# A mixture-of-experts stage: 17 experts on all tokens, the other 47 on the rows routed to them

### What is the reference?

```python
E, K, G, TG, SCALE, CAP = 64, 8, 8, 4, 2.5, 256      # I = 128, the width inside an expert
scores = sigmoid(x @ gate_w.T)
# best 4 of 8 groups by the sum of their two best biased scores, then the best 8 experts in them
topk_idx = top_k(masked(scores + gate_bias), K)[1]
topk_w = take(scores, topk_idx); topk_w = topk_w / (topk_w.sum(-1) + 1e-20) * SCALE
pos = place of each (token, choice) in its expert's list, in order of tokens
valid = pos < CAP                                     # at most 256 rows for one expert
buf[e, pos] = x[token]                                # [64, 256, 256]
y = (silu(buf @ w_gate[e]) * (buf @ w_up[e])) @ w_down[e]
out[token] += y[e, pos] * topk_w * valid
```

### What was edited?

The first 17 experts (`DENSE`) are computed as before, on all tokens, in 34 units. Beside them each token's row is written by indirect DMA from GpSimd to its place in a DRAM tensor `places` (47 experts of 256 places, 258 numbers each: the row, its weight, and the index of its result). There are 64 such DMAs ("move"), of 128 rows each; rows chosen for no later expert go out of bounds and are dropped. The other 47 experts then each read their 256 places, transpose them on PE (`l_turn`), and compute in plain float32, without high and low parts, in four matmuls of 256 columns up and two down. Each result is weighted and written by two indirect DMAs to `results` (8 rows for a token), which is read back at the end, summed over the eight rows and added to `x`. `places` and `results` are blanked by DMA in the second stage. The low parts of the dense weights move from GpSimd to VectorE, `AHEAD` goes from 9 to 6, and weights are held for 15 experts and split for 5. Semaphores of several stages are shared under new names; this part of the diff is left out.

```diff
+        self.blank_rows(sp)
...
+    def blank_rows(self, sp):
+
+        g, on = self.g, Waits(sp)
+        for e in range(LATER):
+            sp.dma_start(self.places[e * CAP:(e + 1) * CAP, :], g("moe_blank")).then_inc(*self.blank.one())
+        for t in range(NT):
+            sp.dma_start(self.results[t * N:(t + 1) * N, :], g("moe_zero")).then_inc(*self.blank.one())
+        on.wait_ge(self.blank, LATER + NT)
 
     def spread(self, h, gr, to, bank, cols, bias):
...
+DENSE = 17
+LATER = EXPERTS - DENSE
+PLACES = LATER * CAP
+ROW = D + 2
+I32 = mybir.dt.int32
...
-    AHEAD = 9
-    NW = 8
-    CHOICE = 12
...
+    AHEAD = 6
+    NW = 15
+    NWP = 5
+    NX = 6
+    NY = 3
+    CHOICE = 11
...
-            self.w, self.wp = sb("w", [P, NW, 3, D]), sb("wp", [P, 2, NW, 3, D], F32R)
+            self.w, self.wp = sb("w", [P, NW, 3, D]), sb("wp", [P, 2, self.NWP, 3, D], F32R)
...
+            self.xr, self.xs = sb("xr", [P, 2, 8, ROW]), sb("xs", [P, self.NX, 2, ROW])
+            self.ys, self.sum = sb("ys", [P, self.NY, 2, D]), sb("sum", [P, 2, D])
...
+        moves = []
+        for r in range(NT // 2):
+            moves.append((("route", r), ("row", 2 * r)))
+            moves += [(("move", 2 * r, q),) for q in range(4)]
+            moves.append((("row", 2 * r + 1),))
+            moves += [(("move", 2 * r + 1, q),) for q in range(4)]
+        later = iter(moves)
         for u in range(self.AHEAD, units):
-            self.plan += [("up", u), ("down", u - self.AHEAD)]
+            self.plan += [*next(later, ()), ("up", u), *next(later, ()), ("down", u - self.AHEAD)]
+        for step in later:
+            self.plan += step
         self.plan += [("down", u) for u in range(units - self.AHEAD, units)]
+        for s in range(LATER + 2):
+            if s < LATER:
+                self.plan.append(("l_turn", s))
+            if 1 <= s <= LATER:
+                self.plan.append(("l_up", s - 1))
+            if s >= 2:
+                self.plan.append(("l_down", s - 2))
...
+        for e in range(DENSE + self.NW):
+            self.load_expert(sp, on, e)
+        for tile in range(2):
+            on.wait_ge(self.put[tile], 8 * (NT // 2))
+        for s in range(self.NX):
+            self.load_places(sp, on, s)
+        for s in range(LATER - self.NX):
+            if DENSE + self.NW + s < EXPERTS:
+                self.load_expert(sp, on, DENSE + self.NW + s)
+            self.load_places(sp, on, self.NX + s)
+        for i in range(self.NY):
+            on.wait_ge(self.ys_out[i], 2 * len(range(i, LATER, self.NY)))
+        for t in range(NT):
+            on.wait_ge(self.summed, t - 4)
+            sp.dma_start(self.yt(t), self.results[t * P * 8:(t + 1) * P * 8, :]
+                         .rearrange("(p k) d -> p (k d)", k=8)).then_inc(*self.xs_in[t % 5].one())
+
+    def load_places(self, sp, on, s):
+        i, y = s % self.NX, s % self.NY
+        on.wait_ge(self.ys_out[y], 2 * (s // self.NY - 1))
+        sp.dma_start(self.xs[:, i, :, :], self.places[s * CAP:(s + 1) * CAP, :]
+                     .rearrange("(p j) d -> p j d", j=2)).then_inc(*self.xs_in[i].one())
+
+    def load_expert(self, sp, on, e):
+        g, i = self.g, e % self.NW
+        if e >= self.NW:
+            if e - self.NW < DENSE:
                 on.wait_ge(self.w_low, e - self.NW + 1)
-            for j, src in enumerate(("moe_wg", "moe_wu")):
-                sp.dma_start(self.w[:, i, j, :].rearrange("p (k n) -> p k n", k=KC),
-                             g(src)[e].rearrange("(k p) n -> p k n", p=P)).then_inc(*self.e_in[i].one())
-            sp.dma_start(self.w[:, i, 2, :], g("moe_wd")[e]).then_inc(*self.e_in[i].one())
+            else:
+                on.wait_ge(self.l_down, e - self.NW - DENSE + 1)
+        for j, src in enumerate(("moe_wg", "moe_wu")):
+            sp.dma_start(self.w[:, i, j, :].rearrange("p (k n) -> p k n", k=KC),
+                         g(src)[e].rearrange("(k p) n -> p k n", p=P)).then_inc(*self.e_in[i].one())
+        sp.dma_start(self.w[:, i, 2, :], g("moe_wd")[e]).then_inc(*self.e_in[i].one())
+
+    def yt(self, t):
+        i = 3 * (t % 5)
+        return self.w[:, i:i + 3, :, :].rearrange("p a j d -> p (a j d)")[:, 0:8 * D]
...
+            elif kind == "move":
+                tile, par = n % 2, n // 2 % 2
+                on.wait_ge(self.routed, n // 2 + 1)
+                on.wait_ge(self.row_x, n + 1)
+                on.wait_ge(self.row_w, 2 * n + 2)
+                for k in (2 * q[0], 2 * q[0] + 1):
+                    pool.indirect_dma_start(
+                        self.places, bass.IndirectOffsetOnAxis(self.place[:, par, tile, k:k + 1], 0),
+                        self.xr[:, tile, k, :], None, bounds_check=PLACES - 1,
+                        oob_is_err=False).then_inc(*self.put[tile].one())
+            elif kind == "l_down":
+                i, y = n % self.NX, n % self.NY
+                on.wait_ge(self.l_y, n + 1)
+                for j in range(2):
+                    pool.indirect_dma_start(
+                        self.results, bass.IndirectOffsetOnAxis(self.xs[:, i, j, D + 1:D + 2].bitcast(I32), 0),
+                        self.ys[:, y, j, :], None, bounds_check=8 * N - 1,
+                        oob_is_err=False).then_inc(*self.ys_out[y].one())
 
...
-    def weights_low(self, pool, on, e):
-        i = e % self.NW
+        on.wait_ge(self.y_full, 4 * (e - self.NWP) + 4)
+        act.activation(self.wp[:, 0, ip, :, :], self.w[:, i, :, :], ACT.Copy).then_inc(*self.w_high.one())
+
+    def weights_low(self, dve, on, e):
+        i, ip = e % self.NW, e % self.NWP
         on.wait_ge(self.w_high, e + 1)
-        pool.tensor_tensor(self.wp[:, 1, i, :, :], self.w[:, i, :, :], self.wp[:, 0, i, :, :].bitcast(F32),
-                           ALU.subtract).then_inc(*self.w_low.one())
+        dve.tensor_tensor(self.wp[:, 1, ip, :, :], self.w[:, i, :, :], self.wp[:, 0, ip, :, :].bitcast(F32),
+                          ALU.subtract).then_inc(*self.w_low.one())
 
...
+            elif kind == "row":
+                tile = u % 2
+                on.wait_ge(self.put[tile], 8 * (u // 2))
+                act.activation(self.xr[:, tile, :, 0:D],
+                               self.xn[:, u:u + 1, :].to_broadcast([P, 8, D]),
+                               ACT.Copy).then_inc(*self.row_x.one())
+            elif kind == "l_turn":
+                on.wait_ge(self.l_turned, u + 1)
+                on.wait_ge(self.l_up, u - 1)
+                act.activation(self.xst[:, u % 2, :, :],
+                               self.banks[u % 2][:, :].rearrange("p (k n) -> p k n", k=KC),
+                               ACT.Copy).then_inc(*self.l_xt.one())
+            elif kind == "l_up":
+                on.wait_ge(self.l_up, u + 1)
+                on.wait_ge(self.l_h, u - 1)
+                act.activation(self.sg2[:, u % 2, :], self.banks[2 + u % 2][:, 0:CAP],
+                               ACT.Silu).then_inc(*self.l_silu.one())
 
...
+            elif kind == "l_up":
+                on.wait_ge(self.l_silu, n + 1)
+                on.wait_ge(self.l_down, n - 1)
+                dve.tensor_tensor(self.hs[:, n % 2, :], self.sg2[:, n % 2, :],
+                                  self.banks[2 + n % 2][:, CAP:2 * CAP], ALU.mult).then_inc(*self.l_h.one())
+            elif kind == "l_down":
+                y = n % self.NY
+                on.wait_ge(self.l_down, n + 1)
+                on.wait_ge(self.ys_out[y], 2 * (n // self.NY))
+                for j in range(2):
+                    done = dve.tensor_scalar(self.ys[:, y, j, :], self.banks[4 + n % 2][:, j * D:(j + 1) * D],
+                                             self.xs[:, n % self.NX, j, D:D + 1], None, ALU.mult)
+                done.then_inc(*self.l_y.one())
+        for t in range(NT):
+            on.wait_ge(self.xs_in[t % 5], len(range(t % 5, LATER, self.NX)) + t // 5 + 1)
+            dve.tensor_reduce(self.sum[:, t % 2, :].rearrange("p (d o) -> p d o", o=1),
+                              self.yt(t).rearrange("p (k d) -> p d k", k=8), AX.X,
+                              ALU.add).then_inc(*self.summed.one())
+            on.wait_ge(self.summed, t + 1)
+            dve.tensor_tensor(c.x[:, t, :], c.x[:, t, :], self.sum[:, t % 2, :],
+                              ALU.add).then_inc(*self.added.one())
 
...
+    def route(self, dve, on, r):
+
+        chain = self.chain
+        two = slice(2 * r, 2 * r + 2)
+        value = self.val[:, two, DENSE:].rearrange("p t (o e) -> p t o e", o=1).to_broadcast([P, 2, 8, LATER])
+        weight = self.wt[:, two, DENSE:].rearrange("p t (o e) -> p t o e", o=1).to_broadcast([P, 2, 8, LATER])
+        best = self.at8[:, :, :].rearrange("p t (k o) -> p t k o", o=1).to_broadcast([P, 2, 8, LATER])
+        on.wait_ge(self.cst_in, 2 * r + 2)
+        on.wait_ge(self.routed, r)
+        on.wait_ge(self.row_w, 4 * r)
+        on.wait_ge(chain, chain.n)
+        for t in range(2):
```

(188 more changed lines are left out.)

55 lines of the change are left out of this document (30 added, 25 removed).

### What did one profiled run look like?

How to read it: one execution, slowest core, us unless ns; L and a number is a source line. 1 busy time by engine, 2 the same in 40 slices (tenths; PEclk the granted TensorE clock), 3 DMA queues, 4 the chain that set the end, 5 groups by cost and what they waited for, 6 DMA issues and landing times. The chain is left out here.

```text
span 4961.9 us, 85570 instructions
## 1 busy us (share of the span) xinstructions
PE 4427.0 (89%) x31624; PEld 3025.6 (61%) x31624; DVE 3249.4 (65%) x7542; ACT 2896.0 (58%) x5798; POOL 1872.0 (38%) x1876
## 2 busy tenths in 40 slices
PE   5899998989789999999999999859999999669999
PEld 3555555547556666666676666635555555358888
DVE  5677777767565666656656666356777777575555
ACT  2666666668556666666666666426666666523332
POOL 2223222215564545445545444223222222035554
PEclk8999999989899999999999999979999999879999
DMA  5655555500110010100001000056555555011110
GB/s 138 131 103 104 104 113 102 94 24 1 56 39 6 23 45 13 54 15 26 33 14 53 16 32 6 13 126 129 108 103 104 110 109 90 12 53 49 49 48 19
DMA packets 189931, 305.60 MB, mean 62 GB/s; under 512 B 19736, under 2 KB 109752, under 8 KB 187832
## 3 DMA queue, kind: packets, MB, share of 16 engines
q1 hardware_dynamic: 189520, 300.13, 27.3%
HBM read 215.81 MB, written 73.40 MB: 58 GB/s over the span
## 5 line engine op out<-in xcount | busy, mean ns | idle before, releaser
L707 DVE TENSOR_REDUCE xa_m_part<-xa_ring 128x1 f32<-128x512 f32 x2048 | 1319.1, 686 | 506.3 <-PE xa_ring L856 491.0
L633 ACT ACTIVATE xa_ex<-xa_sc 128x1024 f32<-128x1024 f32 x1024 | 991.6, 1022 | 114.2 <-PE xa_sc L844 99.0
L856 PE MATMUL xa_ring<-xa_ks,xa_q_base 48*128 48x512 f32 x2048 | 517.8, 498 | 185.6 <-DVE xa_m_part L707 129.4
L870 PE MATMUL xa_pv<-xa_ex,xa_vs 128*17 128x256 f32 x8192 | 547.8, 385 | 1.3 <-issue 1.3
L856 PEld LDWEIGHTS xa_ring<-xa_ks,xa_q_base 48*128 48x128 f32 x2048 | 201.4, 185 | 517.2 <-DVE xa_m_part L707 432.9
L1036 ACT ACTIVATE lt_p<-lt_bank,lt_stat,lt_rq 128x128 f32<-128x128 f32 (+1 forms) x768 | 365.6, 482 | 215.4 <-DVE lt_stat L1006 210.1
L1570 POOL TENSOR_TENSOR lt_r_qk<-lt_r_qk,lt_t_rot 128x512 f32<-128x512 f32 x192 | 243.2, 1267 | 611.1 <-DVE lt_t_rot L1686 606.1
L844 PE MATMUL xa_sc<-xa_q_base,xa_ks 50*128 50x256 f32 x4096 | 423.0, 302 | 26.4 <-ACT xa_k L605 5.2
L844 PEld LDWEIGHTS xa_sc<-xa_q_base,xa_ks 50*128 50x128 f32 x4096 | 346.8, 187 | 117.5 <-ACT xa_vs L620 24.1
L1023 POOL TENSOR_SCALAR lt_p<-lt_p,lt_stat 128x192 f32<-128x192 f32 x384 | 335.0, 876 | 197.8 <-DVE lt_stat L1013 197.8
L2412 PE MATMUL moe_bank<-moe_xp,moe_wp 128*128 128x512 f32 x1536 | 373.3, 392 | 5.9 <-POOL moe_wp L2240 4.2
(11 more groups left out here) (281 smaller groups left out, 8755.1 us busy)
## 6 DMA issues: line engine op xcount, KB each, us to landing
xa_ks<-keys SPq DMA_DIRECT2D x384, 256.0 KB, 9.1
keys<-xa_kp SPq DMA_DIRECT2D x128, 512.0 KB, 3.8
xa_cx<-in_ctx_t SPq DMA_DIRECT2D x64, 512.0 KB, 4.9
lt_wqk<-in_lt_wqkv SPq DMA_DIRECT2D x6, 2048.0 KB, 8.4
lt_w<-in_lt_w SPq DMA_DIRECT2D x6, 1536.0 KB, 6.2
xa_q_base<-xa_m_rows SPq DMA_DIRECT2D x512, 2.0 KB
moe_w<-in_moe_wg SPq DMA_DIRECT2D x64, 128.0 KB, 2.2
moe_w<-in_moe_wu SPq DMA_DIRECT2D x64, 128.0 KB, 2.3
```

What stands on the lines that cost most here:

```text
L633: act.activation(x.ex[:, n % x.NE, :, :], x.sc[n % 2][:, :, :], ACT.Exp).then_inc(*x.ex_done.one())
L707: dve.tensor_reduce(x.m_part[:, i % 2, qt, h, ch:ch + 1], x.bank(n + odd), AX.X, ALU.max).then_inc(*x.dve_out.one())
L856: pe.matmul(x.bank(n + odd), x.q_base[rows, pair, b * S + qt * P:b * S + (qt + 1) * P], x.ks[unit % x.NU][rows, pair % 4, ch * 512:(ch + 1 ...
L870: mm = pe.matmul(x.pv[32 * j:32 * j + x.VW, :], x.vs[:, i % x.NV, kt, 4 * g + j, :], x.ex[:, n % x.NE, 2 * (j % 2) + j // 2, :], start=(kt ...
```

### How fast was the old version?

| what | value |
|---|---|
| time, median of 3 runs | 4963.61 us (4954.37 to 4968.31) |
| the profiled execution | 4963.8 us |
| its span | 4961.9 us |
| TensorE (PE) matmul busy over the span | 4427.0 us (89%) |
| VectorE (DVE) busy | 3249.4 us (65%) |
| ScalarE (ACT) busy | 2896.0 us (58%) |
| GpSimd (POOL) busy | 1872.0 us (38%) |
| DMA, mean over the span | 62 GB/s |

### What did the forecast say?

The prediction took TensorE to bound the last stage. Its terms, 4964 - 220 + 40 (end) + 10 (lead and fill) + 30 (moves) + 8 (later waits), gave 4832; it said 4830 us, range 4765 to 4920.

### Did it help?

Run time went down by 3.4%.

The kernel took 4792.24 us (median of 4, 4787.47 to 4793.41) against 4965.24 us before (median of 4, 4954.37 to 4968.31). The ratio is 0.9658, with a 95% interval of 0.9645 to 0.967: about 3.4% faster, some 173 us.

The account below looks back on a forecast made before the run.

Parts of the forecast that it names:

- 220 us saved on 47 later experts: Expert stage: TensorE time for the 47 later experts falls from about 390 us to 170 us.
- The dense price: TensorE, last stage: 24 matmuls a unit take 4.17 us, so a dense expert takes 8.3 us.
- the forecast's 3.6 us: TensorE, a later expert: twelve float32 records at 0.225 us, 2.7 us, and four transposes at 0.23 us, 0.9 us.
- the forecast's sum: GpSimd, dense part: 34 x 1.3 + 64 x 1.75 = 156 us against 142 us, about 30 us of waits.
- 5 to 10 us lost: Later part: two moves an expert take GpSimd 3 to 4 us beside 3.6 us of TensorE, about level.
- 40 forecast: End: reading 8.4 MB at 250 GB/s takes 34 us; with the last sum of 2.3 us and latencies, about 40 us.
- the shorter lead of 6 units and the fill: Expert stage: these and the change from dense to later experts may cost 10 us; the fill is the later pipeline's.
- the blanking would fit into the second stage: Second stage: blanking 21 MB takes 84 us of DMA and fits there, where DMA has a share of 0.01.
- 8 us for their waits: Later part: the 8 us entered in the sum, where 5 to 10 us lost were expected with GpSimd and TensorE level.
- Its way to slower: GpSimd: at 4 us an indirect DMA, later experts take 376 us and the dense part 300 us; 5140 us, slower 0.10.

### Why the prediction held, and where its steps did not

**Main cause: a later expert takes 3.3 us of TensorE's time and a dense one 8.4 us.** The forecast priced a dense expert at 8.3 us and a later one at 3.6 us, and had 220 us saved on 47 later experts. The dense price holds: an up step takes 2.75 us and a down step 1.43 us, 8.36 us for two of each. With 33 experts dense in place of 17 the stage grew by 77.6 us: 8.26 us for each one put back, less 3.40 us for each later one gone. In the changed kernel a later expert takes 155.6/47 = 3.31 us, and 3.03 us where nothing waits. So 47 x (8.36 - 3.31) = 237 us are saved, 17 more than forecast. Even without waits the forecast's 3.6 us was 0.6 us too much, most of it the transposes: it took them at 0.23 us each from a place where the granted clock was 0.50 (4394 to 4399 us of the kernel before); at a granted clock of 1.00 four take 0.44 us and not 0.9.

By these prices it is the number of rows that saves, and not the missing high and low parts; no run changed the two apart. A float32 matmul of 256 columns costs two records of 0.216 us (eight took 1.73 us), 0.43 us; three products of parts at 1.43/12 = 0.12 us each would cost 0.36 us. Plain float32 is the dearer arithmetic on TensorE; it spares the other engines the splitting.

**GpSimd and the moves: a loss of the right order, not by the forecast's sum.** The moves are the 64 indirect DMAs that write tokens' rows to their places beside the dense experts. The forecast took 1.5 to 2 us for one, an assumption, and compared sums: 156 us on GpSimd against 142 us on TensorE, "so about 30 us" lost. That comparison gives 14 us and not 30. It also saw the moves crowd into some 20 units, at 7.3 to 9.3 us of GpSimd against 4.17 us, but put no price on that. An indirect DMA holds GpSimd for 0.98 us and comes every 1.28 us, so the sum is 64 x 1.28 + 34 x 1.3 = 126 us, below TensorE's 142 us: by the sums nothing should have been lost. Yet the dense part lost 20 us from its first down step on: 145.8 us for work of 125.6 us. The moves are packed into the first 20 units after the lead: 3.2 x 1.28 + 1.3 = 5.4 us of GpSimd in a unit of 4.18 us, and 5.15 us a unit were measured. TensorE idled 15.1 us there, each time for an inner activation that VectorE had not written: 8.3 us where VectorE had idled for GpSimd's low parts, and 6.8 us where VectorE was busy routing rows, new work of 4.1 us or more in a row that the forecast put no price on. With the moves and the routing steps spread over all 28 such units, that part fell from 145.8 to 128.8 us. The pace in each stretch decides, and not the sum; which of the two engines gave how much of the 17 us was not tested apart.

The Trainium skill, in "DMA: Bandwidth & Descriptors", section "Anatomy of one DMA — SWDGE (gpsimd) path", gives a fixed cost of about 2.0 us a DMA, most of it the wait for the write to be confirmed, and it says that this is mainly latency of completion and not of setup. By its fit a DMA of 128 KB takes 2.3 us, an estimate from that page. The last indirect DMA of the changed kernel, at a DMA share of 0.22, landed 2.30 us after its instruction began on GpSimd, so the total agrees. The instruction held GpSimd for 0.98 of them, and 1.32 us came behind it; four others of the later part took 3.8 to 4.1 us in all at a DMA share of 0.80 to 0.90, and 3.3 us at 0.40.

**The later part: a somewhat larger loss, and elsewhere.** The forecast saw GpSimd level with TensorE at 3 to 4 us a later expert and 5 to 10 us lost. GpSimd needs 2 x 1.28 = 2.6 us and isn't the limit. About 13 us were lost, on waits of TensorE for rows read back from DRAM; with the loads of weights beside them left out 8.5 us came back. Whether the bytes of those loads or their 96 issues on the sync queue held the rows up stays open.

**The end: 43.3 us against 40 forecast, but set by VectorE and not by DMA.** The forecast took 34 us for reading 8.4 MB at 250 GB/s and counted one sum of 2.3 us. The sums took 3.58 us each and the additions 0.43 us, 8 x 4.0 = 32 us in a row, behind 11.5 us of last scatters, their completion and the first read. With half of each sum left out and all data still read, the end fell to 31.1 us, and the DMA engines moved 357 GB/s where they had moved 222. The chain of waits of this end: start, length, what.

```profile
4747.38 2.30 DMA results<-moe_ys,moe_xs
...
4749.73 4.88 DMA moe_w<-results
...
4754.64 3.60 DVE moe_sum L2460
...
4758.26 0.42 DVE x_sb L2464
4758.68 3.51 DVE moe_sum L2460
```

**Small terms.** The forecast gave 10 us to the shorter lead of 6 units and the fill. The choice of experts takes as long as before (38.2 us to the first down step against 40.2 us), now with three up steps fewer beside it, 8.2 us of work: 6.2 us lost. That the blanking would fit into the second stage held: the DMA engines moved 337 GB/s from 1068 to 1130 us, 17 GB/s in the kernel before, and the stages from the second to the last one took 3325.6 us, against 3329.2 us before.

**The sum.** 237 saved, less 6 for the shorter lead, 20 for the packed moves and 43 for the end is 168 us; the stage shrank by 167.2 us. The forecast of 4830 us was 38 us too high and 4792 us lies in its range. Its later experts, with 8 us for their waits, saved 25 us too little (212 against 237), its 30 us for the moves were 10 too many and its 10 us for the lead 4 too many, and the end cost 3 us more than its 40. So the bound engine and the main term were right, and the prices of the moves and of the end came near by reasons that did not hold. Its way to slower, 4 us for an indirect DMA, needed three times the 1.28 us at which they follow each other; its terms add up to about 5158 us, and not to the 5140 us that it names.

### What carries over to other kernels?

When an engine gets extra work beside a bound one, compare its time with that of the bound engine in each stretch of the plan: here 126 us fitted into 142 us, and 20 us were lost, 17 of them because the work, on GpSimd and on VectorE, came in 20 of the 28 units. An operation without a price in the trace has two prices, how long it holds its engine and how long until it lands; ask which one the schedule feels. At the end of a kernel, put the consumer's time beside the transfer's before calling it bound by DMA.

### What did the runs show of the hardware?

- An indirect DMA of 128 rows of about 1 KB held GpSimd for 0.98 us, every 1.28 us when several came in a row. Counted from the start of its instruction it landed after 2.30 us at a DMA share of 0.22, after 3.3 us at 0.40, and after 3.8 to 4.1 us at 0.80 to 0.90.
- A sum over eight elements that lie 1 KB apart costs 1.70 us for 1024 more elements (3584 ns for 2048, 1884 ns for 1024), 1.66 ns each. Contiguous sums in the kernel after took 543 ns for 376 elements and 671 ns for 512, each with eight results, which is 128 ns for 136 more, 0.94 ns each. The Trainium skill, "SBUF — State Buffer", section "Door 1: The DMA port swizzle", says that accesses are fast only while they stay within lines of 16 bytes, and that each crossing pays. The numbers agree in direction, but no run here changed the stride alone.
- Reading 1 MB blocks of 8 KB a partition reached 357 GB/s at a DMA share of 0.84 with half of each sum left out; with the blanking from DRAM to DRAM the DMA engines moved 337 GB/s at 0.99 from 1068 to 1130 us, where the kernel before had 17 GB/s.
- PE's granted clock was 0.96 while the moves made it wait, and 1.00 in the same part with the moves spread.
